# Weighed queries in banks of their own, the first norm ahead of the weights, the low halves of the last stage from PSUM, and scores and rankings one turn sooner

## The chip, the cores and the metric

The kernel runs on one core of one Trainium2 chip. The metric is the device time of one execution in microseconds (us). The engines are TensorE (PE), VectorE (DVE), ScalarE (ACT), GpSimd (POOL) and SyncE (SP, which only starts DMAs here). Each works through its own instructions in order and waits for others on semaphores.

## The reference, cut to what matters

`x` is 2048 rows of 512, `adj` a sparse 2048 x 2048 matrix with weights. Four layers follow one another, each fed by a normed and clipped copy of `x` and added back to it. Only the first and the last stage of the kernel are touched; of the reference these parts are computed there:

```python
h = jnp.maximum(_layernorm(x, axis=-1), 0.0)
# layer 0, first of two steps (Xa = Xf = h)
Q = Xa @ W1
K = Xa @ W3
logits = Q @ W2 @ K.T / TAU          # the weighed queries are Q @ W2
Z = Z + (Xf @ U1s[s] + Xa @ U2s[s])  # (R @ Xf) @ U1 is computed as R @ (Xf @ U1)
...
# layer 1
support = jnp.matmul(x, weight)
output = jnp.matmul(adj, support)
return output + bias
...
# layer 3
seq = (x @ W_seq).reshape(N, H, DH)
score1 = jnp.einsum('nhd,d->hn', seq, a1)
score2 = jnp.einsum('nhd,d->hn', seq, a2)
scores = jax.nn.leaky_relu(score1[:, :, None] + score2[:, None, :], negative_slope=ALPHA)
scores = scores + (1.0 - adj)[None, :, :] * MASK_VAL
attn = jax.nn.softmax(scores, axis=-1)
hidden = jnp.einsum('hij,jhd->ihd', attn, seq).reshape(N, D_IN)
return jax.nn.elu(hidden @ W_out + b_out)
```

The mask of layer 3 leaves only the neighbours whose weight lies next to 1, so that a row has few that count: the kernel takes the three largest weights of each row of `adj` (the ranking), fetches their rows of `seq` and attends over these three.

## The kernel before, in words

The 2048 rows are 16 tiles of 128 (T = 16, G = 8 pairs of tiles). Matmuls run in float16. An operand that needs more precision is split into a high half (the float16 nearest to it) and a low half (the rest), so that one product is three matmuls: high with high, high with low, low with high. ACT usually makes the high half, and DVE or POOL the low half by a subtraction. The order on each engine is written out by hand as loops, and semaphores tie them together.

**The head** is the first loop of `stage_front`, 16 turns, one for each tile of `x`. In turn t PE transposes tile t (`turn_h`, 8 transposes, L182), multiplies tile t-1 by U1_1 (`values`, 12 matmuls of 128x512, L171 to L173), then forms the weighed queries of tile t-1 (`weighed`, 2 matmuls, L1397 and L1398), and then queries and keys of tile t (`queries_keys`, 24 matmuls of 128x128). ACT copies the transposes (L1611), norms and clips tile t+1 (`relu`, L1528 and L1530), takes the values and the weighed queries of tile t-1 (`takes`, L1542 and L1544) and the queries and keys of tile t (`qk_highs`, L1536 and L1538). DVE makes low halves of queries and keys (L1760, L1763), the statistics of tile t+2 (L1717 to L1722), the low half of the weighed queries (`p_lows`, L1768), ends the norm (L1729, L1731) and makes the low half of the values (L1773). POOL takes the root for the norm (L1691) and then makes the low half of `h` (L1696), in that order. The weighed queries lie in PSUM in the second 128 columns of the bank that holds the queries. In four of the turns ACT also casts a weight of 1 MB (L1619, L1624) and DVE makes its low half one turn later (L1749, L1754). Ahead of the loop the small weights W1 and W3 are split (L1601 and L1738) and the first tiles are normed.

**The last stage** is `stage_tail`. Its main loop has 16 turns. In turn t PE computes tile t of `adj @ support` (48 matmuls), transposes the normed tile t-2 and forms its `seq` row block t-3. DVE in the same turn adds `x`, norms twice, reads the scores of an earlier tile out of the finished `seq` rows (`weigh`, L2812, and `score`, L2817 to L2820), and in every second turn ranks a row block of `adj` (`rank`, L2824 to L2827). SP loads the panels of `adj` and the row blocks that are ranked. ACT stores the rows with their scores to a table in HBM.

After the loop come 8 groups of two tiles. POOL fetches for each group 6 blocks of 128 table rows by an indirect DMA (`gather`, L2650; 3 neighbours for each of 2 tiles; four buffers). DVE makes the scores (`scores`, L2856 to L2867), ACT the exponential (L3018), and DVE the sums (L2872 to L2876) and six multiplications of 128x512 (`weigh_near`, L2881). PE adds and transposes the three neighbours into PSUM (`turn_near`, 12 matmuls for each tile, L2752). ACT writes the high half (L3024) and a float32 copy into SBUF (L3027), and POOL subtracts the one from the other for the low half (L2979). PE multiplies by W_out (`output`), ACT makes exp and relu of the result (L3033, L3034), and DVE puts the elu together (`elu`, two operations of 128x1024, L2888 and L2891). DVE's order in iteration g is: `weigh_near(g)`, `scores(g + 1)`, `elu(g - 2)`.

## Time and profile before

| what | value |
|---|---|
| median of 3 runs | 1527.36 us (1525.95 to 1530.25) |
| the profiled execution | 1531.5 us |
| its span, first to last instruction | 1527.2 us |
| mean granted clock of TensorE | 0.977 of full speed |
| busy share of the span | PE 92%, DVE 74%, ACT 42%, POOL 38% |

The span is what the rows below are measured in, from its start; the execution holds 4.3 us more around it. The median of the plain runs lies 4.1 us under the profiled execution. A row of the timeline names start, duration, engine, line, operation, output and input, and in square brackets how long the engine had been idle and what released it. The busy share of an engine says little by itself: what counts is which wait ends last in a stage.

### The profile page before, as it was taken

The numbers are of one execution on the slowest core, as the hardware profiler recorded it, in microseconds if no ns is written. First come the engines' busy times: TensorE is split into PE (matmuls) and PEld (weight loads), VectorE is DVE, ScalarE is ACT, GpSimd is POOL, SyncE is SP. The second block draws the span as 40 slices with busy tenths as digits, with TensorE's granted clock in tenths as the row PEclk, the third lists the DMA queues.
The fourth block names the chain that finished last, engine by engine and source line by source line (L and its number), as shares of the span: only waits on it lengthen the run. The fifth ranks groups of instructions, "written<-read, shape, count | busy, mean of one in ns | idle before, by whom it ended". The sixth has DMA issues, their size and how long they took to land. (4 is left out here: it accounts for less than half of the span.)

```text
span 1527.2 us, 21878 instructions
## 1 busy us (share of the span) xinstructions
PE 1401.0 (92%) x7355; PEld 698.5 (46%) x7355; DVE 1131.0 (74%) x2955; ACT 644.6 (42%) x932; POOL 580.4 (38%) x1304
## 2 busy tenths in 40 slices
PE   5778989999999998899999999999998999995586
PEld 3553445445544443344445444544543444442442
DVE  4555668888889842459999999989756666767794
ACT  4553443444344222583764675452444122222233
POOL 2223304313431300164267666862441323322881
PEclk9999999999999999999999999999999999998798
DMA  4322855353535306012111211132440443331661
GB/s 147 97 98 82 288 195 186 125 177 134 183 128 173 118 21 252 31 49 106 59 45 70 97 56 69 70 138 98 146 185 10 164 152 132 148 136 55 181 203 57
DMA packets 54569, 185.59 MB, mean 122 GB/s; under 512 B 7090, under 2 KB 7090, under 8 KB 41524
## 3 DMA queue, kind: packets, MB, share of 16 engines
q1 hardware_dynamic: 42644, 156.36, 28.9%
q0 software_dynamic: 3840, 12.98, 3.0%
q10 hardware_dynamic: 7968, 14.81, 2.6%
q8 instruction: 59, 0.97, 0.3%
q14 instruction: 58, 0.48, 0.1%
HBM read 136.29 MB, written 47.84 MB: 121 GB/s over the span
## 5 line engine op out<-in xcount | busy, mean ns | idle before, releaser
L986 POOL TENSOR_SCALAR p_table<-p_table 128x2 f32<-128x2 f32 x16 | 14.3, 894 | 307.0 <-ACT room L963 306.3
L1152 DVE MAX8 p_cand<-p_below 128x8 f32<-128x64 f32 (+1 forms) x832 | 121.4, 225 | 2.8
L171 PE MATMUL l_all<-room,panel 128*128 128x512 f16 x256 | 97.7, 382 | 4.5 <-PEq L96 4.5
L171 PE MATMUL n_all<-xa,room 128*128 128x512 f16 x256 | 97.0, 379 | 1.6 <-ACT n_h L1584 1.6
L172 PE MATMUL l_all<-room,panel 128*128 128x512 f16 x256 | 97.7, 382 | 0.0
L173 PE MATMUL l_all<-room,panel 128*128 128x512 f16 x256 | 97.5, 381 | 0.0
L171 PE MATMUL n_all<-xv,panel 128*128 128x512 f16 x256 | 97.5, 381 | 0.0
L172 PE MATMUL n_all<-xv,panel 128*128 128x512 f16 x256 | 97.3, 380 | 0.0
L173 PE MATMUL n_all<-xv,panel 128*128 128x512 f16 x256 | 97.3, 380 | 0.0
L172 PE MATMUL n_all<-xa,room 128*128 128x512 f16 x256 | 97.0, 379 | 0.0
L173 PE MATMUL n_all<-xa,room 128*128 128x512 f16 x256 | 97.0, 379 | 0.0
L171 PE MATMUL p_out_r<-p_xb,panel 128*128 128x512 f16 x256 | 97.0, 379 | 0.0
L172 PE MATMUL p_out_r<-p_xb,panel 128*128 128x512 f16 x256 | 97.0, 379 | 0.0
L173 PE MATMUL p_out_r<-p_xb,panel 128*128 128x512 f16 x256 | 97.0, 379 | 0.0
L171 PE MATMUL p_out_a<-xa,room 128*128 128x512 f16 x256 | 97.0, 379 | 0.0
L172 PE MATMUL p_out_a<-xa,room 128*128 128x512 f16 x256 | 97.0, 379 | 0.0
L173 PE MATMUL p_out_a<-xa,room 128*128 128x512 f16 x256 | 97.0, 379 | 0.0
L963 ACT ACTIVATE room<-n_all,p_table 128x2048 f32<-128x2048 f32 x16 | 31.5, 1968 | 119.8 <-DVE p_table L1138 119.8
L2248 ACT CAST room<-p_logits 128x512 f16<-128x512 f32 x64 | 32.9, 599 | 115.1 <-PE p_logits L2123 115.1
L1146 DVE SCALAR_TENSOR_TENSOR p_below<-room,p_table 128x2048 f32<-128x2048 f32 x32 | 73.9, 2348 | 7.1 <-POOL p_table L1127 6.9
L1172 DVE MAX8 p_top<-p_cand 128x8 f32<-128x256 f32 (+1 forms) x208 | 70.4, 379 | 6.4 <-issue 0.4
L2264 ACT ACTIVATE p_unused<-room,p_table 128x2048 f16<-128x2048 f32 x32 | 64.1, 2002 | 7.8 <-POOL p_table L1093 5.8
(406 smaller groups left out, 3699.0 us busy)
## 6 DMA issues: line engine op xcount, KB each, us to landing
panel<-panels SPq DMA_DIRECT2D x32, 1024.0 KB, 4.8
room<-in_adj SPq DMA_DIRECT2D x20, 1024.0 KB, 7.5
room<-in_adj_panels SPq DMA_DIRECT2D x16, 1024.0 KB, 6.4
panels<-panel SPq DMA_DIRECT2D x16, 1024.0 KB, 9.2
near<-in_adj SPq DMA_DIRECT2D x8, 1024.0 KB, 6.9
table<-l_row ACTq DMA_DIRECT2D x16, 264.0 KB, 2.1
panel<-in_x SPq DMA_DIRECT2D x16, 256.0 KB, 3.7
hu<-n_hu ACTq DMA_DIRECT2D x16, 256.0 KB, 2.3
```

Source lines behind the costliest of these rows:

```text
L171: pe.matmul(out, ah, bh, start=start and i == 0, stop=False)
L172: pe.matmul(out, ah, bl, start=False, stop=False)
L173: last = pe.matmul(out, al, bh, start=False, stop=stop and i == n - 1)
L963: act.activation(self.e[:, t % (2 * self.E)], self.ps_l[:, :], ACT.Exp, bias=self.val["neg_max"][:, par, b:b + 1], scale=L, accum_out=self ...
L986: pool.tensor_scalar(v["goal"], v["total"], P_TOP, None, ALU.mult)
L1146: dve.scalar_tensor_tensor(out=self.below[:, b], in0=self.e[:, i], scalar=self.val["t"][:, par, b:b + 1], in1=self.e[:, i], op0=ALU.is_lt, ...
L1152: dve.max(self.cand[:, b, g], self.below[:, b, g * self.width:min(N, (g + 1) * self.width)])
L1172: dve.max(self.top[:, b, eight], self.cand[:, b].rearrange("p g k -> p (g k)"))
L2248: act.copy(et[:, t % 2, 0, 4 * c:4 * c + 4].rearrange("p j n -> p (j n)"), ps_l[:, chunk(c)]).then_inc(e_high, 1)
L2264: act.activation(unused[:, :], source, ACT.Relu, bias=bias, scale=1.0, accum_out=sel.val["over"][:, p % 3, b:b + 1]).then_inc(sel.probed, 1)
```

## The change

Six things change.

- The weighed queries get two banks of their own (2 and 3, by turns). `queries_keys(t)` no longer waits for the low half of the weighed queries of tile t-1 (`p_low`). It waits for the low halves of queries and keys of tile t-1 instead, and `weighed(t)` for `p_low` of tile t-2.
- At the start ACT norms tile 0 before it casts W1 and W3, and DVE ends the norm of tile 0 and begins that of tile 1 before it makes the low halves of W1 and W3.
- In the main loop of the last stage `weigh` and `score` stand together at the end of a turn and take tile t-3, not t-4.
- The rankings run in turns 0, 1, 3, 5, ... 13, not 0, 2, 4, ... 14, and SP loads their row blocks to match.
- In the groups the low half is made by DVE, which reads PSUM itself (`low_near`, after `scores(g + 1)` and ahead of `elu(g - 2)`). ACT's float32 copy and POOL's subtraction go.
- PE's transposes for the next group wait for the low half (`h_low`) where they waited for the copy.

```diff
@@ stage_front
+        ps_p = [banks[2 + b][:, 0:P] for b in range(2)]
@@ PE, weighed(t)
                     pe.wait_ge(q_low, t + 1)
-                    pe.wait_ge(k_low, t + 1)
-                    pe.matmul(ps_q[:, P:2 * P], m.w2[:, 0, 0], qs[:, b], start=True, stop=False)
-                    pe.matmul(ps_q[:, P:2 * P], m.w2[:, 1, 0], qs[:, b], start=False, stop=True).then_inc(p_ready, 1)
+                    wait(pe, p_low, t - 1)
+                    pe.matmul(ps_p[b], m.w2[:, 0, 0], qs[:, b], start=True, stop=False)
+                    pe.matmul(ps_p[b], m.w2[:, 1, 0], qs[:, b], start=False, stop=True).then_inc(p_ready, 1)
@@ PE, queries_keys(t)
                     pe.wait_ge(h_read, t + 1)
-                    wait(pe, p_low, t)
+                    wait(pe, q_low, t)
+                    wait(pe, k_low, t)
@@ ACT, ahead of the loop
+                relu(0)
                 act.wait_ge(raw13_loaded, 32)
                 for i, w in enumerate((m.w1, m.w3)):
                     for part in halves:
                         act.activation(w[:, 0, :, part], raw13[:, i], ACT.Copy, scale=SW).then_inc(small_high, 1)
-                relu(0)
@@ DVE, ahead of the loop
                 norm(0)
-                small_lows()
                 norm_end(0)
                 norm(1)
+                small_lows()
                 u_lows(0)
@@ stage_tail, SP
-                    if t % 2:
-                        sp.wait_ge(ranked, t // 2 + 1)
-                        sp.dma_start(adj_row[:, :], m.adj_rows[t + 2]).then_inc(row_loaded, 16)
+                    if (t == 0 or t % 2) and t < T - 3:
+                        k = (t + 3) // 2
+                        sp.wait_ge(ranked, k)
+                        sp.dma_start(adj_row[:, :], m.adj_rows[2 * k + 1]).then_inc(row_loaded, 16)
@@ PE, turn_near(g)
-                        wait(pe, h_copied, 2 * g + b - 1)
+                        wait(pe, h_low, 2 * g + b - 1)
@@ DVE
+                def low_near(g):
+                    for b in range(2):
+                        dve.wait_ge(h_high, 2 * g + b + 1)
+                        dve.tensor_tensor(turned4[:, g % 2, b, 1].rearrange("p c n -> p (c n)"), ps_h[:, b],
+                                          turned4[:, g % 2, b, 0].rearrange("p c n -> p (c n)"), ALU.subtract).then_inc(h_low, 1)
@@ DVE, the main loop
                 for t in range(T):
                     add_support(t)
-                    if t < T - 1:
-                        weigh(t - 4)
                     parts_of(0, t, 1.0, pow1, norm1)
-                    if t < T - 1:
-                        score(t - 4)
                     add_norm(t)
-                    if t % 2 == 0:
-                        rank(t + 1)
+                    if (t == 0 or t % 2) and t < T - 2:
+                        rank(2 * ((t + 3) // 2) - 1)
                     parts_of(1, t, SX, pow2, norm2)
-                for t in range(T - 5, T):
+                    if t < T - 1:
+                        weigh(t - 3)
+                        score(t - 3)
+                for t in range(T - 4, T):
                     weigh(t)
                     score(t)
@@ DVE, the groups
                         weigh_near(g)
                         if g + 1 < G:
                             scores(g + 1)
+                        low_near(g)
@@ POOL, the groups
-                    for b in range(2):
-                        pool.wait_ge(h_copied, 2 * g + b + 1)
-                        pool.tensor_tensor(turned4[:, g % 2, b, 1].rearrange("p c n -> p (c n)"), hidden[:, b],
-                                           turned4[:, g % 2, b, 0].rearrange("p c n -> p (c n)"), ALU.subtract).then_inc(h_low, 1)
                     if g + 3 < G:
                         wait(pool, h_ready, 2 * g)
                         gather(pool, m, g + 3)
@@ ACT, take_near(g)
                         act.copy(turned4[:, g % 2, b, 0].rearrange("p c n -> p (c n)"), ps_h[:, b]).then_inc(h_high, 1)
-                        wait(act, h_low, 2 * g + b - 1)
-                        act.wait_ge(h_high, 2 * g + b + 1)
-                        act.copy(hidden[:, b], ps_h[:, b]).then_inc(h_copied, 1)
```

The next rows show what stands on PE in the head between the values of one tile and the queries and keys of the next, in the first such turn. `n_qs` are the queries of the tile before, `w_11` is W2, `w_9` is W1 and `room` the transposed tile. Before:

```order
L173 MATMUL n_all<-room 128x512
L1397 MATMUL n_all<-n_qs,w_11 128x128 [waits n_k_low_37,n_q_low_34,n_small_low_17]
L1398 MATMUL n_all<-n_qs,w_11 128x128
L171 MATMUL n_all<-room,w_9 128x128 [waits n_p_low_40,n_h_read_31]
L172 MATMUL n_all<-room,w_9 128x128
```

The same place in the changed kernel:

```order
L173 MATMUL n_all<-room 128x512
L1398 MATMUL n_all<-n_qs,w_11 128x128 [waits n_q_low_34,n_small_low_17]
L1399 MATMUL n_all<-n_qs,w_11 128x128
L171 MATMUL n_all<-room,w_9 128x128 [waits n_k_low_37,n_q_low_34,n_h_read_31]
L172 MATMUL n_all<-room,w_9 128x128
```

No matmul moves. The wait for `p_low` at the first matmul of the queries is gone, and the waits for `q_low` and `k_low` of the tile before stand there.

On DVE the middle of a group of the last stage read as follows before, from the last two operations of `scores` to the multiplications:

```order
L2865 TENSOR_REDUCE l_peak<-l_score 128x32
L2867 TENSOR_TENSOR l_score<-l_score,l_peak 128x96
L2888 SCALAR_TENSOR_TENSOR room<-room 128x1024
L2891 SCALAR_TENSOR_TENSOR room<-room 128x1024
L2872 TENSOR_REDUCE l_total<-l_weight 128x32
L2874 RECIPROCAL l_inv<-l_total 128x32
L2876 TENSOR_TENSOR l_weight<-l_weight,l_inv 128x96
L2881 TENSOR_TENSOR near<-near,l_weight 128x512 x6
```

The same stretch of the changed kernel:

```order
L2868 TENSOR_REDUCE l_peak<-l_score 128x32
L2870 TENSOR_TENSOR l_score<-l_score,l_peak 128x96
L2890 TENSOR_TENSOR panel<-l_all,panel 128x512 x2
L2897 SCALAR_TENSOR_TENSOR room<-room 128x1024
L2900 SCALAR_TENSOR_TENSOR room<-room 128x1024
L2875 TENSOR_REDUCE l_total<-l_weight 128x32
L2877 RECIPROCAL l_inv<-l_total 128x32
L2879 TENSOR_TENSOR l_weight<-l_weight,l_inv 128x96
L2884 TENSOR_TENSOR near<-near,l_weight 128x512 x6
```

Two subtractions of 128x512 that read PSUM (`l_all`) have come in ahead of the elu.

POOL ended the stage like this before, where `near` is the gathers' buffer and `panel` holds the halves and the copy:

```order
L2970 MEMSET panel 128x128
L2650 DMA near<-table,near_index 128x528 x18
L2979 TENSOR_TENSOR panel<-panel 128x512 x2
L2650 DMA near<-table,near_index 128x528 x6
L2979 TENSOR_TENSOR panel<-panel 128x512 x6
```

The changed kernel, from the same place on to the end of the stage:

```order
L2970 TENSOR_TENSOR l_split<-l_h_88,l_split 128x512
L2978 MEMSET panel 128x512
L2979 MEMSET panel 128x128
L2652 DMA near<-table,near_index 128x528 x48
L2706 UNCONDITIONAL_BRANCH
```

The 48 gathers now stand in one row, with nothing but their own waits between them.

## Rows read from the trace of the kernel before

**Rows 1.** Two windows of the span; the first row names the columns.

```profile
core 0: us, PE busy (x) PEld busy (x) DVE busy (x) ACT busy (x) POOL busy (x), PEclk, DMA share, GB/s
240.00:1100.00 860.00, 842.00 (x4191) 410.66 (x4190) 696.80 (x2070) 407.14 (x549) 363.90 (x1012) 0.99 0.30 106
1192.00:1383.00 191.00, 191.00 (x964) 89.76 (x963) 134.51 (x267) 44.97 (x69) 54.82 (x58) 1.00 0.37 137
```

**Rows 2.** Timeline of PE, one ordinary turn of the head.

```profile
59.25 0.22 PE L171 MATMUL n_all<-room,w 128*128 128x128 f16 x1 [1.16 <-DVE qw L1768]
...
60.59 0.61 PE L182 MATMUL n_all<-ident,xa 128*128 128x128 f16 x8
...
63.68 0.22 PE L1398 MATMUL n_all<-n_qs,w 128*128 128x128 f16 x1
...
65.06 0.22 PE L171 MATMUL n_all<-room,w 128*128 128x128 f16 x1 [1.16 <-DVE qw L1768]
```

**Rows 3.** Waits in the head: who waited for whom, total us, times, longest.

```profile
PE n_all L171 <- DVE qw L1768: 20.5, 15, 1.9
```

**Rows 4.** Timeline of PE, a turn behind the cast of a weight.

```profile
49.62 0.22 PE L1398 MATMUL n_all<-n_qs,w 128*128 128x128 f16 x1
...
51.78 0.22 PE L171 MATMUL n_all<-room,w 128*128 128x128 f16 x1 [1.94 <-DVE qw L1768]
```

**Rows 5.** Timeline of ACT, the cast of a weight and the copy behind it.

```profile
46.90 1.90 ACT L1624 ACTIVATE room<-room 128x2048 f16<-128x2048 f32 x1
...
48.70 0.58 ACT L1611 COPY room<-n_all 128x512 f32<-128x512 f32 x1
```

**Rows 6.** Timeline of DVE and POOL, the low half of a weight and what follows.

```profile
52.69 2.28 DVE L1754 SCALAR_TENSOR_TENSOR room<-room 128x2048 f16<-128x2048 f32 x1
...
56.55 0.15 DVE L1722 TENSOR_SCALAR n_parts<-n_moments 128x1 f32<-128x1 f32 x1
...
57.30 1.16 POOL L1696 TENSOR_TENSOR xa<-n_h,xa 128x512 f16<-128x512 f32 x1
```

**Rows 7.** Timeline of ACT at the start of the head.

```profile
11.55 1.91 ACT L1604 ACTIVATE room<-room 128x2048 f16<-128x2048 f32 x1 [0.48 <-DMA room<-in_L_gnn_U]
```

**Rows 8.** Timeline behind the last stage's main loop, ACT and DVE.

```profile
1399.19 0.60 ACT L3009 ACTIVATE l_row<-l_all 128x512 f32<-128x512 f32 x1 [2.85 <-PE l_all L173]
...
1399.69 1.29 DVE L2812 TENSOR_TENSOR l_weighed<-l_row,l_a_rows 128x512 f32<-128x512 f32 x2
...
1402.49 1.28 DVE L2812 TENSOR_TENSOR l_weighed<-l_row,l_a_rows 128x512 f32<-128x512 f32 x2
```

**Rows 9.** Timeline of DVE in the groups of the last stage.

```profile
1421.71 3.75 DVE L2881 TENSOR_TENSOR near<-near,l_weight 128x512 f32<-128x512 f32 x6
...
1461.61 6.21 DVE L2881 TENSOR_TENSOR near<-near,l_weight 128x512 f32<-128x512 f32 x6
...
1469.07 0.26 DVE L2867 TENSOR_TENSOR l_score<-l_score,l_peak 128x96 f32<-128x96 f32 x1
...
1469.25 1.22 DVE L2888 SCALAR_TENSOR_TENSOR room<-room 128x1024 f32<-128x1024 f32 x1
...
1472.77 6.22 DVE L2881 TENSOR_TENSOR near<-near,l_weight 128x512 f32<-128x512 f32 x6
...
1491.13 0.26 DVE L2856 TENSOR_TENSOR l_score<-near,score 128x96 f32<-128x96 f32 x1 [0.98 <-DMA near<-table,near_index]
...
1496.36 4.50 DVE L2881 TENSOR_TENSOR near<-near,l_weight 128x512 f32<-128x512 f32 x6
```

**Rows 10.** Timeline of ACT and POOL in the same groups.

```profile
1469.55 0.57 ACT L3024 CAST panel<-l_all 128x512 f16<-128x512 f32 x1
...
1470.69 0.59 ACT L3024 CAST panel<-l_all 128x512 f16<-128x512 f32 x1
...
1475.55 2.28 POOL L2979 TENSOR_TENSOR panel<-panel 128x512 f16<-128x512 f32 x2
```

**Rows 11.** Timeline of DVE in the first stage, subtractions that read PSUM.

```profile
203.75 2.48 DVE L1781 TENSOR_TENSOR room<-n_all,room 128x512 f16<-128x512 f32 x4
```

More of the change, by code:

```diff
@@ L1543, in takes @@
                     act.wait_ge(p_ready, t + 1)
-                    act.activation(m.qw[:, cols(t)], ps_q[:, P:2 * P], ACT.Copy, scale=1.0 / SW).then_inc(p_high, 1)
+                    act.activation(m.qw[:, cols(t)], ps_p[t % 2], ACT.Copy, scale=1.0 / SW).then_inc(p_high, 1)
                 def first_share(t):
@@ L1767, in p_lows @@
                     dve.wait_ge(p_high, t + 1)
-                    dve.scalar_tensor_tensor(out=m.qw[half, cols(t)], in0=ps_q[half, P:2 * P], scalar=1.0 / SW,
+                    dve.scalar_tensor_tensor(out=m.qw[half, cols(t)], in0=ps_p[t % 2][half], scalar=1.0 / SW,
                                              in1=m.qw[half, cols(t)], op0=ALU.mult, op1=ALU.subtract).then_inc(p_low, 1)
@@ L2698, in stage_tail @@
         weights_scored, exp_made, weighted = sem("weights_scored"), sem("exp_made"), sem("weighted")
-        h_ready, h_high, h_copied, h_low = sem("h_ready"), sem("h_high"), sem("h_copied"), sem("h_low")
+        h_ready, h_high, h_low = sem("h_ready"), sem("h_high"), sem("h_low")
         z_ready, ez_made, rz_made, res_made = sem("z_ready"), sem("ez_made"), sem("rz_made"), sem("res_made")
@@ L2897, in _ @@
                     add_support(t)
-                    if t < T - 1:
-                        weigh(t - 4)
-                    parts_of(0, t, 1.0, pow1, norm1)
-                    if t < T - 1:
-                        score(t - 4)
-                    add_norm(t)
-                    if t % 2 == 0:
-                        rank(t + 1)
-                    parts_of(1, t, SX, pow2, norm2)
-                for t in range(T - 5, T):
+                    parts_of(0, t, 1.0, pow1, norm1)
+                    add_norm(t)
+                    if (t == 0 or t % 2) and t < T - 2:
+                        rank(2 * ((t + 3) // 2) - 1)
+                    parts_of(1, t, SX, pow2, norm2)
+                    if t < T - 1:
+                        weigh(t - 3)
+                        score(t - 3)
+                for t in range(T - 4, T):
                     weigh(t)
```

## The prediction

> **What bounds the kernel now.** I read the windows first, since the change touches three stretches of a long program. Between 240 and 1100 us PE is busy 842 of 860 us, and in the last stage's main loop 191 of 191 [rows 1]. So whatever makes the head end earlier should arrive at the end whole, and nothing is to be had in that main loop. Its 964 matmuls at 68 a turn are 14.2 turns, 13.4 us each.
>
> In the head I read PE's timeline and the table of waits. One turn takes 65.06 - 59.25 = 5.81 us, and PE stands still once in it, between the weighed queries of one tile and the queries of the next [rows 2]. This wait occurs 15 times and names DVE's low half of the weighed queries [rows 3]. In the turns that follow a weight's cast it is 1.94 instead of 1.16 us [rows 4].
>
> In the last stage I read the chain of waits and then DVE and POOL side by side. The chain runs through DVE's scores behind the main loop, then through POOL's gathers, then through the last group. In the groups DVE has no idle time worth the name until the last, where it waits 0.98 us for a gather, and a group takes 1472.77 - 1461.61 = 11.16 us [rows 9]. So POOL and DVE are both full there, and an edit that unloads one and loads the other must be summed on both.
>
> **The banks of the weighed queries.** PE waits 65.06 - 63.68 = 1.38 us from one matmul's start to the next [rows 2]; without the wait that is about 0.06, the pitch of the 24 matmuls between 59.25 and 60.59. Gained: 1.32 us in 15 turns, 19.8. The four turns behind a cast give 0.78 more each [rows 4], 3.1. Together 22.9, which agrees with 20.5 us of idle time and 15 times 0.17 until a matmul's start shows as such [rows 3]. The waits that take its place (`q_low` and `k_low` of the tile before, `p_low` two tiles back) were met a whole product of values earlier. What is late next is the low half of `h`, which POOL makes for the transposes. In an ordinary turn PE now needs 5.81 - 1.32 = 4.49 us; POOL's low half ended at 57.30 + 1.16 = 58.46, and the transposes began at 60.59 [rows 2, 6], 2.1 us later, so 0.8 us of cover is left. Behind a weight there is none. The low half of a weight begins on DVE 2.85 us after the weighed queries' last matmul has ended (49.62 + 0.22 to 52.69), of which 0.78 is ACT's delay by the cast [rows 4, 6]. From its start to the end of the next variance are 56.70 - 52.69 = 4.01 us, and from there POOL's root and low half take 58.46 - 56.70 = 1.76. That makes 2.07 + 4.01 + 1.76 = 7.84 us after the weighed queries, while PE will want the transposes 4.49 + 1.34 = 5.83 after them. It is 2.0 us late, and 2.8 with ACT's delay; the cast itself holds ACT for 1.80 us [rows 5]. I take 2.5 for each of the four weights, so 10.0 go back. The head gives 12.9. The bounds are 22.9 (nothing goes back) and 7.7 (ACT's 1.80 comes on top of 2.0, four times).
>
> **The first norm ahead of the weights.** The transposes of tile 0 can start some 2 us earlier, but ACT copies them only behind the cast of U1_1, which waits for its DMA until 11.55 [rows 7]. That transfer hides the whole edit, on DVE too, where the low half of U1_1 follows the same cast. I take 0. Were the load's landing to move, it could be half a microsecond either way, since the next tile of `x` is now asked for earlier and shares the DMA engines.
>
> **Scores and rankings.** In the main loop DVE is busy 134.5 of 191 us [rows 1], 9.4 of 13.4 a turn, and PE never waited for it, so the moved work is hidden by PE. The two rankings in a row in turns 0 and 1 fall where no scores are made yet. SP's wait for the second ranking stands ahead of a panel that is needed more than a turn later. If that cover were gone, each microsecond by which a turn of DVE exceeds 13.4 would cost one. Behind the loop one `weigh` and `score` fewer stands between the last norm and the last table row: 1402.49 - 1399.69 = 2.80 us [rows 8]. The last one must not find its row missing: ACT has it at 1399.19 + 0.60 = 1399.79, just when DVE will want it (1399.69), and ACT's earlier scores let it come a little sooner. I take 2.8, the bounds are 1.5 (the last row late) and 2.8. It moves the first gather, and all behind it.
>
> **Low halves from PSUM.** Removed from POOL: two subtractions, 2.28 us a group [rows 10]. Added to DVE: two subtractions of 128x512 from PSUM; four such took 2.48 us, 0.62 each [rows 11]. They wait for ACT's high halves, which start 0.48 us after the last operation of `scores` (1469.55 and 1469.07) and, without the copy between, 0.48 later; the second ends 1.55 us after it [rows 9, 10]. Then DVE's second subtraction runs to 2.3 us after it, where the elu began 0.18 us after it before (1469.25) [rows 9]. So 2.14 us more on DVE in each group, and behind the waiting subtraction stand the elu and the next group's weights, for which PE waits. Against that, the six multiplications took 3.75 us in the first group, when POOL had no subtraction to make, and 6.22 in the later ones, one of which holds POOL's 1475.55 to 1477.83 in it [rows 9, 10]. If they all take 3.75, a group is 11.16 + 2.14 - 2.47 = 10.8 us. DVE then bounds the groups alone. The gathers, in one row, run ahead. The last scores come 3.8 us earlier: 1.1 because the third group's gather no longer shares POOL with a subtraction, 0.33 in each of four groups, and 1.4 in the last interval, which now holds no wait (0.98) [rows 9]. In the last group the multiplications were already down to 4.50 us [rows 9], so there DVE loses 2.14 - 0.75 = 1.4, less the 0.33 counted for it. That leaves 2.7. The bounds are 4 (the subtractions hide in waits) and -9.7 (the multiplications stay at 6.22 in five groups, 12.4).
>
> On this last point the Trainium skill has a rule, "SBUF — State Buffer", section "SBUF: two separate sides": VectorE and GpSimd share one pair of ports, and whichever starts first holds it for its whole instruction. The long multiplications in rows 9 agree. Taken for every GpSimd instruction the rule would hold them up beside the gathers as well, and the sum would be the third case below.
>
> **Sum.** 12.9 + 0 + 2.8 + 2.7 = 18.4 us. Against the profiled execution that is 1531.5 - 18.4 = 1513.1. The median of the plain runs lies 4.1 under that execution: 1509.
>
> **The rivals.**
> 1. The weights give nothing back: PE's turns are 4.49 us throughout, the gain is 22.9 + 5.5 = 28.4, the time 1499. For it: DVE may have run through its queue while PE was busy. Against it: POOL takes the root before the low half, so that the chain above is in line.
> 2. All head turns are bound by ACT and POOL, about 5.2 us instead of 4.49. For it: only 0.8 us of cover is left. That costs 0.7 in 11 turns, 7.8, and gives 1517.
> 3. The multiplications stay slow beside the gathers. DVE's 2.14 are then not paid for: 12.4 us more, a gain of 6.0, 1521. Against it speak the 3.75 us of the first group, which ended before POOL's first subtraction.
> 4. Slower: DVE's turn in the last stage's main loop becomes longer than PE's. `weigh` and `score` filled DVE's waits for ACT and POOL and now stand behind them; and rankings fall two in a row. It decides from a mean turn of 13.4 + 18.4/16 = 14.6 us on; at 15.1 it costs 27 us, and the time is 1536. Against it: 9.4 us busy a turn [rows 1].
> 5. The wait in the head only moves to `k_low`: 15 times as long as now, so that about 5.5 us remain as gain, 1522. Against it: that low half is made ahead of the values' matmuls.
>
> **How the numbers follow.** Chances: the forecast 0.60, rival 1 0.10, rival 2 0.12, rival 3 0.12, rival 4 0.03, rival 5 0.03. From no change this kernel can be told at about 0.3%, 4.6 us. The forecast and rivals 1, 2 and most of 3 and 5 lie beyond that: faster 0.94, the same 0.03, slower 0.03. The forecast's own range is 1504 to 1514 (the head's bounds narrowed to 9 to 18). With rivals 1 to 3 in part the range is 1500 to 1519.
>
> **What the profile after would show.** In the head: no wait for `qw` on PE, turns of 4.5 us, and waits for POOL's low half behind the four weights only, of about 2.5 us each in sum. Queries of tile 0 no earlier than before. After the main loop four `weigh` instead of five, and the first gather 2.8 us nearer to the last product. In the groups multiplications of 3.75 us, a group of 10.8, POOL's 48 gathers without a gap until they wait for a buffer, and no wait of DVE for a gather behind the second group. The prediction is wrong if the turns of the head stay above 5.2 us, if the multiplications keep 6 us, or if PE waits in the main loop.

## The result and the profile after

The changed kernel takes 1508.26 us (median of 4 runs, 1507.18 to 1510.13), where the kernel before took 1528.80 in the same session (4 runs, 1525.95 to 1532.27). The ratio is 0.9866, with a 95% interval of 0.9841 to 0.9891. Repeated in a later session among the experiments it was 1510.45 against 1526.21, a ratio of 0.9897 (0.9880 to 0.9915). So the change is worth 20.5 us by the first comparison and 15.8 by the second.

The two windows of [rows 1], the second one put where the last stage's main loop now stands:

```profile
core 0: us, PE busy (x) PEld busy (x) DVE busy (x) ACT busy (x) POOL busy (x), PEclk, DMA share, GB/s
240.00:1100.00 860.00, 842.00 (x4176) 409.43 (x4175) 694.71 (x2061) 403.55 (x544) 360.50 (x990) 0.99 0.31 111
1176.00:1367.00 191.00, 191.00 (x963) 89.76 (x962) 139.85 (x272) 45.78 (x70) 51.02 (x59) 1.00 0.37 137
```

Nothing in between has changed: PE is as busy as before. From the first logits to the last `x2` of the main loop (DVE's addition of `x` to the last product with `adj`, L2834 before and L2837 now) it was 1264.60 us before (119.19 to 1383.79) and is 1264.64 now (103.22 to 1367.86). What the head gains arrives whole.

**The head.** The waits of PE in it, to be laid beside [rows 3] (who waited for whom, total us, times, longest):

```profile
PE n_all L182 <- POOL xa L1698: 8.5, 7, 2.6
...
PE n_all L1398 <- DVE n_qs L1762: 1.0, 4, 0.4
```

The 20.5 us for DVE's `qw` are gone. The transposes (L182) now wait for POOL's low half of `h`. One of these seven waits, the longest (2.64 us, at 19.36), stands ahead of the first weighed queries and was there before too (2.63 us, at 19.63). The other six, 5.8 us in all, are new. An ordinary turn, beside [rows 2]:

```profile
77.46 0.22 PE L1398 MATMUL n_all<-n_qs,w 128*128 128x128 f16 x1
...
78.91 0.61 PE L182 MATMUL n_all<-ident,xa 128*128 128x128 f16 x8
...
81.95 0.22 PE L1398 MATMUL n_all<-n_qs,w 128*128 128x128 f16 x1
```

From weighed queries to weighed queries it is 81.95 - 77.46 = 4.49 us, and PE never stands. A turn behind a weight, on DVE, POOL and PE, answers to [rows 4] and [rows 6]:

```profile
45.27 0.22 PE L1398 MATMUL n_all<-n_qs,w 128*128 128x128 f16 x1
...
47.62 2.28 DVE L1756 SCALAR_TENSOR_TENSOR room<-room 128x2048 f16<-128x2048 f32 x1
...
50.28 0.23 PE L1398 MATMUL n_all<-n_qs,w 128*128 128x128 f16 x1 [0.36 <-DVE n_qs L1762]
...
51.48 0.15 DVE L1724 TENSOR_SCALAR n_parts<-n_moments 128x1 f32<-128x1 f32 x1
...
51.72 0.55 POOL L1693 TENSOR_TENSOR n_parts<-n_parts,minus_half 128x1 f32<-128x1 f32 x1 [5.33 <-DVE n_parts L1724]
...
52.23 1.15 POOL L1698 TENSOR_TENSOR xa<-n_h,xa 128x512 f16<-128x512 f32 x1
...
53.44 0.62 PE L182 MATMUL n_all<-ident,xa 128*128 128x128 f16 x8 [1.24 <-POOL xa L1698]
```

This is the chain of the prediction, link by link: the low half of the weight on DVE, behind it the variance (until 51.63), POOL's root, POOL's low half (until 53.38), the transposes. In three of the four weights a shorter wait comes ahead of it, and that one is ACT's. While ACT casts the weight, the high half of `h` is late, POOL waits for it, and the transposes for POOL:

```profile
30.61 1.90 ACT L1621 ACTIVATE n_u<-room 128x2048 f16<-128x2048 f32 x1
...
34.42 1.16 POOL L1698 TENSOR_TENSOR xa<-n_h,xa 128x512 f16<-128x512 f32 x1 [0.84 <-ACT xa L1532]
...
35.63 0.62 PE L182 MATMUL n_all<-ident,xa 128*128 128x128 f16 x8 [0.70 <-POOL xa L1698]
```

Of the 6.8 us for which PE stands in the turns of the head, 2.1 are of this kind (three times 0.70), 3.7 end the chain through DVE (three times 1.24 or 1.25), and 1.0 are the four waits for the low half of the queries.

**The start.** ACT, beside [rows 7]:

```profile
11.28 1.91 ACT L1606 ACTIVATE room<-room 128x2048 f16<-128x2048 f32 x1 [1.10 <-DMA room<-in_L_gnn_U]
...
13.30 0.57 ACT L1613 COPY room<-n_all 128x512 f32<-128x512 f32 x1
```

ACT reaches the wait for the load of U1_1 earlier and waits longer, 1.10 us where it was 0.48. The copy of the first transposes stands behind that.

**Behind the main loop**, beside [rows 8]:

```profile
1382.38 0.60 ACT L3014 ACTIVATE l_row<-l_all 128x512 f32<-128x512 f32 x1 [2.85 <-PE l_all L173]
...
1383.76 1.29 DVE L2815 TENSOR_TENSOR l_weighed<-l_row,l_a_rows 128x512 f32<-128x512 f32 x2
...
1389.70 1.24 POOL L2652 DMA_INDIRECT near<-table,near_index  x1 [10.87 <-DMA table<-l_row]
```

From the last `x2` (1367.86) to the first gather are 21.84 us; before they were 24.62. The last row was ready (1382.98) before DVE took it (1383.76).

**The groups**, DVE first, beside [rows 9]:

```profile
1459.57 0.26 DVE L2870 TENSOR_TENSOR l_score<-l_score,l_peak 128x96 f32<-128x96 f32 x1
...
1460.65 1.29 DVE L2890 TENSOR_TENSOR panel<-l_all,panel 128x512 f16<-128x512 f32 x2 [0.82 <-ACT panel L3029]
1461.85 1.22 DVE L2897 SCALAR_TENSOR_TENSOR room<-room 128x1024 f32<-128x1024 f32 x1
...
1465.37 3.70 DVE L2884 TENSOR_TENSOR near<-near,l_weight 128x512 f32<-128x512 f32 x6
```

The six multiplications take 3.70 us, not 6.22. DVE now waits 0.82 us for ACT's high half and makes the two subtractions in 1.29; the elu begins 2.28 us after the last operation of `scores`. A group takes 10.76 us in the second half (the scores of two groups stand at 1458.23 and 1468.99). ACT and POOL, beside [rows 10]:

```profile
1460.05 1.05 ACT L3029 CAST panel<-l_all 128x512 f16<-128x512 f32 x2
```

```profile
1412.64 1.11 POOL L2652 DMA_INDIRECT near<-table,near_index  x1 [0.30 <-issue]
```

POOL's 48 gathers stand in one row like this one, until 1451.54. Six multiplications of DVE beside them take 3.75 to 3.83 us, against 3.70 in the groups behind the last gather:

```profile
1412.24 3.79 DVE L2884 TENSOR_TENSOR near<-near,l_weight 128x512 f32<-128x512 f32 x6
```

### The profile page after: what moved, and what is told of

It is laid out like the page before. It is cut to its first block and busy times, and to the rows that moved or that the text cites. A ratio compares the mean times of both kernels' runs of the same rounds, so it can differ in the third digit from the quotient of the medians.

```text
span 1506.6 us, 21847 instructions
## 1 busy us (share of the span) xinstructions
PE 1397.8 (93%) x7355; PEld 695.9 (46%) x7355; DVE 1128.4 (75%) x2971; ACT 635.0 (42%) x916; POOL 551.3 (37%) x1288
```

## The experiments

The theory after the result was that of the prediction: the head gives some 13 us, of which about 10 of 23 are lost again to the chain that begins with a weight's low half; scores 2.8; the groups a little. The rivals were that a part named as worth nothing does something (the first comparison gave more than the sum), and that the multiplications are fast for another reason than that POOL has no subtraction. First each part alone, in one session on one chip.

**The banks alone.**

```diff
-                    pe.matmul(ps_q[:, P:2 * P], m.w2[:, 0, 0], qs[:, b], start=True, stop=False)
+                    pe.matmul(ps_p[b], m.w2[:, 0, 0], qs[:, b], start=True, stop=False)
...
-                    wait(pe, p_low, t)
+                    wait(pe, q_low, t)
+                    wait(pe, k_low, t)
```

> The kernel before with the banks of the weighed queries alone. My theory: PE's wait for the low half of the weighed queries goes (22.9 us over 15 turns) and about 10 come back behind the four weights, where POOL's low half of h is late. From the first L1397 of the head (25.54 before) to the first logits (119.19 before) 93.65 us become about 79, of which 1.7 is the stretch at half clock that the execution before had at 53 to 56 us; the time falls by 13 to 16 us. Rival (the first norm's edit carries part of the head's gain, since the changed kernel reached its first weighed queries 1.25 us sooner): here that matmul stands at 25.5 as before. Rival (nothing comes back): the stretch is 70 us, the time falls by 23.

Measured: 1516.43 us against 1527.46, ratio 0.9922 (0.9905 to 0.9938), 11.0 us by the medians and 9.5 to 14.5 by the interval, where 13 to 16 were expected. From the first weighed queries to the last it is 76.77 us (25.88 to 102.65), the same as in the changed kernel. So all of the head's gain comes from this part.

**The order of the first norm alone.**

```diff
+                relu(0)
                 act.wait_ge(raw13_loaded, 32)
...
-                relu(0)
                 act.wait_ge(u_loaded[0], 16)
...
                 norm(0)
-                small_lows()
                 norm_end(0)
                 norm(1)
+                small_lows()
```

> The kernel before with the first norm's edit alone. The prediction said 0, since the cast of U1_1 waits for its DMA. The changed kernel's trace showed the first weighed queries at 24.3 instead of 25.5 us. Theory: the edit does this, 0.3 us by an earlier landing and 0.9 by TensorE's clock, which rises earlier after the earlier transposes; then L1397 first stands at 24.3 here too, and the time falls by about 1 us, which is within what can be told. Rival: it comes with the banks; then 25.5 here.

Measured: 1528.64 us, ratio 1.0006 (0.9996 to 1.0017). No effect on the time. The first weighed queries stand at 23.77 us, even earlier than the theory had them (24.3), but the kernel with the low halves alone, which lacks this edit, has them at 24.13. ACT comes earlier to the same load and waits for it:

```profile
11.23 1.91 ACT L1604 ACTIVATE room<-room 128x2048 f16<-128x2048 f32 x1 [1.17 <-DMA room<-in_L_gnn_U]
```

**Scores and rankings alone.**

```diff
-                    if t < T - 1:
-                        weigh(t - 4)
...
+                    if t < T - 1:
+                        weigh(t - 3)
+                        score(t - 3)
...
```

> The kernel before with scores and rankings one turn sooner alone. Theory: four passes of weigh and score behind the main loop instead of five, 2.8 us between the last x2 (1383.79 before) and the first gather (1408.41 before), so 21.8 instead of 24.6 us, and nothing in the main loop, whose 13.4 us a turn stay PE's. Rival: DVE's turn becomes longer than PE's and PE shows waits for x2 in the main loop; then the time rises by more than 2.8.

Measured: 1524.65 us, ratio 0.9979 (0.9969 to 0.9988), 2.8 us. From the last `x2` to the first gather it is 21.83 us (1383.81 to 1405.64). The three kernels measured beside it without the edit have 24.6.

**The low halves alone.**

```diff
+                def low_near(g):
+                    for b in range(2):
+                        dve.wait_ge(h_high, 2 * g + b + 1)
+                        dve.tensor_tensor(turned4[:, g % 2, b, 1].rearrange("p c n -> p (c n)"), ps_h[:, b], ...
...
-                        act.copy(hidden[:, b], ps_h[:, b]).then_inc(h_copied, 1)
```

> The kernel before with the low halves of the last stage from PSUM alone. Theory: multiplications of 3.75 us instead of 6.22, a group of 10.8 instead of 11.16, the last scores 3.8 us nearer to the first ones (72.5 before) and the end 2.7 nearer (108.6 from the first scores to the end of the span before): about 2 to 3 us in all. Rival (the gain of the changed kernel in this stretch, 2.1 us, belongs to something else): no change here.

Measured: 1525.25 us, ratio 0.9993 (0.9982 to 1.0003). The time alone doesn't tell this part from nothing. In the trace the scores of the eight groups lie 7.71, 8.53, 9.64, 11.20, 10.85, 10.74 and 10.75 us apart, 69.4 in sum; with the groups of before in the same session (the first-norm kernel) it is 7.70, 9.28, 9.27, 11.48, 11.16, 11.16, 11.16, 71.2 in sum. From the first scores to the end of the span it is 107.1 us, against 107.6, 107.7 and 108.2 in the three others. So by the trace the part gives 0.5 to 1.1 us here: of the 1.8 us between the scores some is lost again in the last group, as the prediction has it. Beside it, the head of this kernel is that of before, and yet it took 89.82 us from the first weighed queries to the last, and the kernel before 91.49 in its profiled execution. The difference is in one turn, 8.24 us long, in which the granted clock was 0.50 for about 3.4 us. With 89.8 the head's gain is 89.82 - 76.77 = 13.05 us.

The four parts sum to 11.0 - 1.2 + 2.8 + 2.2 = 14.8 us of medians.

**The whole change again**, in one session with the three kernels that follow it.

> The changed kernel once more, for its time beside the kernel before on one chip. The pieces seen so far add to 13.05 (head) + 2.8 (scores) + 1.2 (low halves) = 17.0 us, the first comparison said 20.5 with an interval of 16.6 to 24.3. Theory (the pieces are all there is, and the rest was the scatter of a few executions): 17 to 19 us, a ratio of 0.988 to 0.989. Rival (the parts help one another by 3 us more): 0.9866 again.

Measured: 1510.45 us against 1526.21, 15.8 us. That is under the 17 to 19 expected, and the interval (13.0 to 18.3) holds the 17.0 of the pieces; the rival's 0.9866 lies outside it. The head is 76.78 us (25.29 to 102.07), from `x2` to the gather 21.82, from the first scores to the end 106.2. The profiled pair of the first comparison was 119.19 - 103.22 = 15.97 us apart at the logits, 2.9 more than 13.05. Of this, 1.25 lie ahead of the first weighed queries (25.54 and 24.29) and 1.67 in the turn of 8.24 us. Both come and go between executions of the same head: the low halves' kernel has 24.13 and no such turn, the scores' kernel 25.51 and has it.

The first of the two differences can be read from PE's rows too. The last products of values ahead of the first weighed queries, in the kernel before:

```profile
24.29 0.63 PE L171 MATMUL n_all<-room 128*128 128x512 f16 x1
24.72 0.63 PE L172 MATMUL n_all<-room 128*128 128x512 f16 x1
```

They follow one another at 0.43 us, which is also their pitch between 54.23 and 55.94 in the turn of 8.24 us, where the granted clock is 0.50; elsewhere it is 0.21 to 0.22. The column of the granted clock reads 1.00 at this early place, so that the half clock is inferred from the pitch here. In the kernel before all of the 12 products ahead of the weighed queries run at the slow pitch, in the changed kernel 7 of them, and in the first-norm kernel 5.

**POOL's low half ahead of its root.**

```diff
-                    root(t + 2)
                     low_h(t + 1)
+                    root(t + 2)
```

> The changed kernel with POOL's order in the head turned round: the low half of h of tile t+1 ahead of the root for tile t+2. Theory: behind a weight the transposes wait for POOL's low half, and that stands behind the root, which waits for DVE's variance, which stands behind DVE's low half of the weight. Then the second long turn of each pair (6.20 us) falls to about 4.7, and the wait moves in part to DVE (which now waits for the root): the first becomes up to 6.6. Together 0.7 us less for each weight, 2 to 3 in all. Rival (the transposes wait for ACT's work behind its cast, not for the root): the turns stay 5.74 and 6.20.

Measured: 1506.82 us (one run), the head 76.27 us, 0.5 less where 2 to 3 were expected. The long turns of a pair, 5.74 and 6.20 us, became 6.54 and 4.79. Of the 3.6 us by which the run is faster, 2.6 lie ahead of the first weighed queries (22.72, not 25.29). PE's waits in the head:

```profile
PE n_all L182 <- POOL xa L1698: 4.9, 5, 1.9
PE n_all L1398 <- DVE n_qs L1762: 3.9, 4, 1.0
```

That is 3.6 us less for POOL, of which 0.8 are in the wait ahead of the first weighed queries (1.88 us, not 2.64), and 2.9 more for DVE's low half of the queries. The root was one link; DVE, 2.28 us behind because of the weight, is late for everything that it makes, and the next product in line meets that. The waits of 0.7 us behind ACT's cast stayed, four times 0.75 now. POOL's low half itself takes 2.12 instead of 1.16 us where it begins beside the low half of a weight on DVE (48.06, DVE 46.89 to 49.17).

**The weights in halves**, ACT's cast and DVE's low half alike, over two turns each, with POOL's order swapped.

```diff
-                    if t - 1 in split_at:
-                        low_weight(split_at[t - 1])
+                    for s in range(2):
+                        if t - 1 - s in split_at:
+                            low_weight(split_at[t - 1 - s], s)
...
-                        sp.wait_ge(w_low, i + 1)
+                        sp.wait_ge(w_low, 2 * i + 2)
```

> As pool_swap, and each of the four weights of the loop cast and subtracted in two halves, in two turns that follow one another, on ACT and DVE. Theory: what goes back in the head is that 1.8 us on ACT and 2.3 us on DVE come in one piece into a turn that has 0.8 us to spare; in pieces of 0.95 and 1.2 no turn is longer than 4.7 us, and of the 9.4 us by which the 15 turns (76.8) exceed 15 of 4.49 at least 8 go: 68 us from first to last, a time 7 to 9 us under the changed kernel. Rival (what goes back is a matter of the sum of ACT's and DVE's work, or of loads): the sum is the same, so 76 us remain.

Measured: 1508.70 us (1503.25 to 1511.79), ratio 0.9881 (0.9850 to 0.9912), the head 77.38 us: no gain. But the first turns, with the same halves in them, are 4.5 to 4.8 us. From the eighth on they reach 7.94. DVE waits there for a tile of `x`:

```profile
DVE n_stats L1721 <- DMA panel<-in_x: 9.9, 2, 5.6
```

SP starts that load behind its wait for the weight's low half, which is complete one turn later now. The turn of 7.94 us holds a wait of PE of 3.29 us and, behind it, a granted clock of 0.50 for about 3.4 us. The first turns support the theory; the kernel as a whole tests SP's queue instead, and as a test of the halves it is inconclusive.

**The last stage's subtraction behind the elu.**

```diff
-                        low_near(g)
                     if 0 <= g - 2 < G:
                         elu(g - 2)
+                    if g < G:
+                        low_near(g)
```

> The changed kernel with DVE's low halves behind the elu instead of ahead of it. Theory: DVE waits 0.82 us in each group for ACT's high half, and nothing else binds the groups; behind the elu the wait is gone, a group is 10.0 instead of 10.8, and with five groups that hold an elu about 4 us go, 68.9 to 65 from the first scores to the last. Rival (the groups are bound by PE or the gathers just behind DVE): a group stays above 10.5 us.

Measured: 1505.59 us (1503.63 to 1507.53), ratio 0.9866 (0.9845 to 0.9887), 4.9 us under the changed kernel of the same session (the two intervals just overlap; the trace gives 3.5). The wait for ACT is filled by the elu:

```profile
1457.03 0.25 DVE L2859 TENSOR_TENSOR l_score<-near,score 128x96 f32<-128x96 f32 x1
...
1458.53 1.22 DVE L2897 SCALAR_TENSOR_TENSOR room<-room 128x1024 f32<-128x1024 f32 x1
...
1460.97 1.28 DVE L2890 TENSOR_TENSOR panel<-l_all,panel 128x512 f16<-128x512 f32 x2
...
1463.25 3.70 DVE L2884 TENSOR_TENSOR near<-near,l_weight 128x512 f32<-128x512 f32 x6
1466.87 0.25 DVE L2859 TENSOR_TENSOR l_score<-near,score 128x96 f32<-128x96 f32 x1
```

A group is 1466.87 - 1457.03 = 9.84 us, not 10.75: the 0.82 us of waiting and a little more. From the first scores to the end it is 102.7 us, not 106.2.

**The weights in halves, and SP's queue put right.** SP waits for the low halves in turns 7, 12 and 16, not 6, 10 and 14, and asks for the second late weight in turn 6, ahead of these waits. The casts of the three late weights begin in turns 4, 9 and 14, not 4, 8 and 12. POOL's swapped order stays.

```diff
-        split_at = {4: 0, 8: 1, 12: 2}
+        split_at = {4: 0, 9: 1, 14: 2}
...
+                    if t == 6:
+                        sp.wait_ge(u_low, 3)
+                        load_weight(1)
+                    if t in (7, 12, T):
+                        i = (7, 12, T).index(t)
+                        sp.wait_ge(w_low, 2 * i + 2)
...
```

> As halves_swap, with SP's queue put in order: there the load of a tile of x stood behind SP's wait for a low half that now ends one turn later, DVE stood still 9.9 us for it, and the turns from the eighth on were no better. Now the weights' loads no longer wait for the stores, the casts stand in turns 4 and 5, 9 and 10, 14 and 15, and no load of x waits for one. Theory: all 15 turns are 4.5 to 4.8 us, 69 us from the first to the last weighed queries instead of 76.8, and the time falls 7 to 8 us under the changed kernel's. Rival (loads of x limit the head at this pace anyhow): DVE still waits for x, and 73 us or more remain.

Measured: 1498.09 us (1495.35 to 1499.05) against 1527.59, ratio 0.9801 (0.9786 to 0.9816). All turns but the last (4.04) are between 4.49 and 4.79 us, the head 68.47 us (21.78 to 90.25), 8.3 less than the changed kernel's. The waits of PE between 18 and 96 us:

```profile
PE n_all L1432 <- DVE xv L1785: 1.9, 1, 1.9
PE n_all L182 <- POOL xa L1701: 1.9, 1, 1.9
```

Both are single ones, at the end of the head and in its first turn. On DVE and POOL a half of a weight passes without anyone waiting:

```profile
47.84 1.22 DVE L1766 SCALAR_TENSOR_TENSOR room<-room 128x1024 f16<-128x1024 f32 x1
...
49.21 1.16 POOL L1701 TENSOR_TENSOR xa<-n_h,xa 128x512 f16<-128x512 f32 x1 [2.44 <-ACT xa L1533]
...
51.18 0.61 PE L182 MATMUL n_all<-ident,xa 128*128 128x128 f16 x8
```

POOL's low half ends at 50.37, 0.8 us before the transposes want it. DVE and ACT do the same work for the weights as before, so it was not its amount but its length in one piece that PE had to wait for. This run cuts both engines' pieces and swaps POOL's order, and does not part them: the swap alone gave 0.5 us, and the 2.1 us of waits behind ACT's cast are gone together with those behind DVE's low half. DVE still waits once for a tile of `x`, 1.3 us, and PE does not notice. A further 2.5 us lie ahead of the first weighed queries (21.78 where the changed kernel had 24.29, and 25.29 when it was run again). Against 24.29, 0.6 are an earlier start of the transposes (18.74, not 19.36), and 1.9 are the pitch of the matmuls behind it: here all 12 products of values follow one another at 0.21 to 0.22 us, where 7 did so at 0.43. Whether the program brings that about, no run shows; POOL's swap alone still had 4 at 0.43.

**Both**, the spread weights and the subtraction behind the elu.

> spread and low_after_elu together, as a version that should beat both kernels. Theory: the two stretches do not touch, so the gains add: 8 and 4 us under the changed kernel, 1497 to 1499, a ratio of about 0.981 to the kernel before. Rival: the head's gain is lost behind it, in the transfers that follow the head; then PE shows waits between 105 and 240 us.

Measured: 1495.40 us (1494.15 to 1497.94), ratio 0.9795 (0.9781 to 0.9808), 2.7 us under the one before it. The two intervals overlap; the span from the first scores to the end is 102.6 us against 106.9, so the trace shows the group's gain that the ratio does not separate. This is the fastest of all kernels here, 32 us under the kernel before of its session, where the change studied was 20.5 and 15.8 under that of its own.

**POOL's subtractions back, with nobody waiting for them.** Per group POOL makes two subtractions of 128x512 whose result is not used. Nothing of the computation is left out.

```diff
+                pool.wait_ge(turn_ready, T)
                 for g in range(G):
+                    for b in range(2):
+                        pool.wait_ge(low, T + 2 * g + b)
+                        pool.tensor_tensor(split[:, b, 1], h4[:, b], split[:, b, 0], ALU.subtract).then_inc(low, 1)
                     if g + 3 < G:
```

> The changed kernel with two subtractions of 128x512 on POOL in each group that nobody uses (the low half of the last two tiles of the sequence, made again), in the place of those that the kernel before had. Theory: DVE's multiplications are held up by POOL's subtractions and by nothing else that the change took away, so they are 6.2 us again in the groups that hold one, and a group becomes 13.2 us. Rival (ACT's float32 copy or the gathers' spacing made them long): they stay at 3.7 to 3.8, and only POOL is busier.

Measured: 1524.24 us (one run); from the first scores to the end 119.2 us, 13 more than in the changed kernel. Four places of DVE and POOL:

```profile
1412.91 2.39 POOL L2989 TENSOR_TENSOR l_split<-l_h,l_split 128x512 f16<-128x512 f32 x2
...
1414.28 4.69 DVE L2884 TENSOR_TENSOR near<-near,l_weight 128x512 f32<-128x512 f32 x6
...
1432.53 2.71 DVE L2897 SCALAR_TENSOR_TENSOR room<-room 128x1024 f32<-128x1024 f32 x1
...
1432.99 3.27 POOL L2989 TENSOR_TENSOR l_split<-l_h,l_split 128x512 f16<-128x512 f32 x2
...
1438.34 3.79 DVE L2884 TENSOR_TENSOR near<-near,l_weight 128x512 f32<-128x512 f32 x6
...
1468.80 9.87 POOL L2989 TENSOR_TENSOR l_split<-l_h,l_split 128x512 f16<-128x512 f32 x6
...
1474.51 6.51 DVE L2884 TENSOR_TENSOR near<-near,l_weight 128x512 f32<-128x512 f32 x6
```

Where the multiplications overlap a pair by 1.0 us (1414.28 to 1415.30) they take 4.69; where none runs (1438.34) they take 3.79; beside the last six, by 4.2 us, 6.51. An elu beside a pair goes from 1.22 to 2.71 and the pair from 2.28 to 3.27. It was expected that the run would rebuild the old groups, with multiplications of 6.2 us and 13.2 us a group, and it does not: two pairs overlap the multiplications by 1.0 us, three fall beside the elu, only the last six multiplications are above 4.69 us, and the groups behind the first take 10.0 to 15.0 us. In the changed kernel only the gathers run beside the multiplications, and the time is 3.70 to 3.83. ACT's float32 copy is absent from both kernels. So it is POOL's subtraction that slows DVE, the gathers hardly do, and the third rival is excluded by both sides.

**The low half of a weight made twice.**

```diff
+                    dve.drain()
+                    dve.scalar_tensor_tensor(out=split_w[:, 1], in0=raw_w[i], scalar=SW, in1=split_w[:, 0],
+                                             op0=ALU.mult, op1=ALU.subtract).then_inc(w_low, 1)
```

> The changed kernel with DVE's low half of each of the three late weights made twice (2.3 us more in one turn, three times). Theory: DVE's low half of a weight stands in the chain that the transposes wait for, so each of the three pairs of turns grows by nearly the whole 2.3 us: 76.8 to 83 or 84 from the first to the last weighed queries. Rival (ACT's cast holds the turn, DVE is only late beside it): under 2 us in all.

Measured: 1519.00 us (one run), the head 87.40 us, 10.6 longer than in the changed kernel, where 6 to 7 were expected. That is more than three times 2.28 = 6.8. The turns in which the second low half stands are 2.37, 2.38 and 3.15 us longer than in the changed kernel, as long as the low half (or more); the turns behind them are 0.63, 0.60 and 1.51 longer too. PE's wait before the first of these, and the clock in the windows around it:

```profile
52.43 0.23 PE L1398 MATMUL n_all<-n_qs,w 128*128 128x128 f16 x1 [2.73 <-DVE n_qs L1765]
```

```profile
core 0: us, PE busy (x) PEld busy (x) DVE busy (x) ACT busy (x) POOL busy (x), PEclk, DMA share, GB/s
48.00:52.00 4.00, 1.70 (x8) 0.59 (x6) 3.92 (x2) 1.66 (x3) 0.00 (x0) 1.00 0.00 0
...
54.00:56.00 2.00, 1.37 (x14) 1.10 (x13) 1.56 (x4) 0.28 (x1) 1.53 (x2) 0.50 1.03 254
```

PE was busy 1.70 of 4 us, and then the granted clock fell from 1.00 to 0.50, that is from 2.4 to 1.2 GHz, for about 3.4 us. The same happened behind the waits of 2.59 us (at 76.42) and 3.38 us (at 101.14). So DVE's low half is on PE's path at its full length, and the waits it causes cost more than themselves, through the clock.

## Why the prediction was right, step by step

The forecast was 1509 us, the measured medians are 1508.3 and 1510.5. The sum was 18.4 us; the milestones of the traces give 13.05 + 0 + 2.8 + 1.5 = 17.3, the medians 20.5 in the first session and 15.8 when the change was measured again. The mechanisms hold; that the forecast lies within 1 us of 1508.3 is in part luck, since the sum was 1.1 us too large and the kernel before stood 1.4 us higher in that session (1528.8) than the forecast's 1527.4.

**The head's wait.** Confirmed. The 1.32 us of an ordinary turn went: 4.49 us is the figure that was forecast, and it was measured in the turns without a weight in them. Fourteen such turns and the last one, which is shorter (4.05 now, 5.36 before), would be 66.9 us, and it is 76.8, so 9.9 us were given back. The forecast was 10.0.

**The chain behind a weight.** Confirmed by its links. From the low half's start to the end of the next variance it is 51.63 - 47.62 = 4.01 us, the same as the prediction worked out, and POOL needs 53.38 - 51.63 = 1.75 (1.76). The excess of the turns around the four weights is 3.0, 2.2, 3.0 and 1.6 us, where 2.5 was taken for each. The prediction saw one wait of 2.0 to 2.8 us per weight; it came as two or three shorter ones, in three of the four weights the first of them through ACT's cast, to which it had given 0.78 of the 2.8. One step was too simple: `q_low` was said to be met a whole product earlier. It is not, behind a weight (four waits, 1.0 us in all), and exchanging POOL's two steps showed that this wait stands right behind POOL's: in the turns of the head it took over all of the 2.9 us that POOL's gave up. The run with the low half made twice changes the length of DVE's one piece of work alone, and the head grows by 10.6 us: that DVE's link is on the path is shown. The run with the weights spread in halves cuts ACT's piece too, and the head shrinks by 8.3: how much of that is DVE's and how much ACT's is not shown by a run, only by the waits of the changed kernel (3.7 + 1.0 and 2.1 us).

**The first norm.** Confirmed as nothing, alone (1.0006) and in the trace, by the load named.

**Scores and rankings.** Confirmed: 2.79 us in the trace and 2.8 in the time. DVE's cover in the main loop shrank, though. PE is still busy for 191 of 191 us, but DVE's waits for PE fell from 36.5 us in 13 places to 11.1 in 5, as its waits for POOL and ACT grew from 12.1 us to 29.8. The three longest are now:

```profile
DVE room L2846 <- ACT l_h L3042: 13.2, 15, 0.9
DVE l_parts L2805 <- POOL l_parts L2973: 12.0, 15, 1.4
DVE l_x L2837 <- PE l_all L173: 11.1, 5, 4.1
```

The fourth rival named this mechanism. It did not decide, but 11.1 us of cover over 14 turns is all that is left of it.

**The low halves.** The mechanism was right and the size was off. The group (10.8 forecast, 10.75 measured), the multiplications (3.75 and 3.70), the elu's start behind the scores (2.3 and 2.28) and the row of gathers came as said. The whole was put at 2.7 us and is 0.5 to 1.1 alone and 1.5 to 1.8 in the changed kernel (106.5 and 106.2 us from the first scores to the end, against a mean of 108.0 in four kernels with the old groups). The term that was too large is the last interval: 1.4 us were credited to it, 0.98 of them for DVE's wait for a gather [rows 9]. The three other executions with the old groups have 11.10 to 11.16 us in that interval and not 12.22, so that wait belonged to the profiled execution and was not a steady cost of the kernel.

**The reference point.** The profiled execution of before was 1531.5 us, with a half-clock turn in the head (1.67 us), the wait for the gather (about 1) and first weighed queries 1.4 us later than in the fastest execution of the same head in it, and the medians of before in three later sessions are 1526.2, 1527.5 and 1527.6. Taking 4.1 us off for the way from that execution to the medians was needed, and these three together are of that size; the prediction took the difference over without saying what it was made of. Without it the forecast would have been 1513.

**The rivals.** The first (1499, nothing given back) is excluded by 9.9 us, and yet spreading the weights reached its head: 68.5 us. The second (turns of 5.2) is excluded by 4.49. The third and the fifth are excluded by the 3.70 us and by PE's table of waits, in which `k_low` doesn't stand.

## What to carry to other kernels

When a wait that occurs in every turn is removed, look next at the longest single pieces of work on the engines that feed the turn: they had been hidden by that wait, and each now costs about its length less the remaining cover. Cut them into shorter pieces before looking for anything else (here 2.28 us on DVE became twice 1.22, and ACT's cast was halved too, with 0.8 us of cover, and the waits went), and then check which loads stand in a queue behind their completion. An engine that must wait for a high half should be given its independent work first; that exchange gave more here (3.5 us) than moving the subtraction did (1.5 to 1.8).

## What the runs showed of the hardware

- A subtraction of two SBUF operands on POOL (128x512, 1.14 us each) holds up DVE's multiplications of SBUF operands (by 0.9 us for an overlap of 1.0, by 2.8 for one of 4.2), and is itself drawn out, from 2.28 to 3.27 for a pair beside the elu, and from 1.16 to 2.12 for one beside the low half of a weight. Indirect gathers on POOL cost six multiplications 0.13 us at most: 3.75 to 3.83 us beside them and 3.70 without. The rule quoted in the prediction from the Trainium skill ("SBUF — State Buffer", section "SBUF: two separate sides") agrees with the first. The prediction widened it to every GpSimd instruction; for a VectorE instruction with two SBUF inputs that section limits it to GpSimd instructions that read SBUF. Only the widened rule is against the gathers' 0.13 us.
- Where PE had stood for 2.6 to 3.4 us between two turns of the head, its granted clock fell to 0.50 behind that, for about 3.4 us, four times out of four (2.73, 2.59 and 3.38 us with the low half made twice, 3.29 with the weights in halves). Behind waits of 1.94 us it fell in some executions and not in others, with the same code: behind one of four in two of the profiled executions, behind none of four in two others.
- The first weighed queries start between 24.1 and 25.5 us in three kernels whose code up to there is the same, and between 23.8 and 25.9 with those that have the banks or the first norm as well. Most of it is how many of the 12 products ahead of them run at 0.43 and not 0.21 us, from 4 to all 12. With the turn of 8.24 us a single profiled execution holds 1 to 3 us that no part of the program explains, as much as each of three of the four parts of this change is worth.
